# Layer 3's experts with 640 fixed rows each, in tiles of 256, 256 and 128, and one weight load per expert

### What does this kernel compute?

```python
cap = int(N * K * CF / E)                      # 2048 * 2 * 1.25 / 8 = 640
logits = x @ Wg.T
top_v, top_i = jax.lax.top_k(logits, K)
gates = jax.nn.softmax(top_v, axis=-1)
flat_e = top_i.reshape(N * K)
...
onehot = jax.nn.one_hot(flat_e, E, dtype=jnp.int32)
pos = jnp.cumsum(onehot, axis=0) - 1
pos_f = jnp.take_along_axis(pos, flat_e[:, None], axis=1)[:, 0]
keep = pos_f < cap
pos_safe = jnp.where(keep, pos_f, cap)
exp_batches = jnp.zeros((E, cap, d), x.dtype).at[flat_e, pos_safe].set(x[tok], mode='drop')
h = jnp.einsum('ecd,edf->ecf', exp_batches, W1)        # W1: 8 x 256 x 1024
inp, gate = jnp.split(h, 2, axis=-1)
h = jax.nn.gelu(inp, approximate=False) * gate
exp_out = jnp.einsum('eci,eid->ecd', h, W2)            # W2: 8 x 512 x 256
gathered = exp_out[flat_e, jnp.minimum(pos_safe, cap - 1)]
contrib = jnp.where(keep, gates_f, 0.0)[:, None] * gathered
out = jax.ops.segment_sum(contrib, tok, num_segments=N)
```

### What was edited?

Layer 3 gives each of its 8 experts a fixed range of 640 rows (5 units of 128), taken as two tiles of 256 (F) and one of 128 (H): 24 tiles, 40 units of 128 rows, instead of 23 tiles and 46 units. An expert's place is a constant, so the count of tiles for each expert, their running sum and the list of each tile's expert are no longer worked out in layer 3. SyncE loads the weights by plain DMAs, once for each expert: the first two ahead of the wait for the scatters, once layer 3's attention has finished its scores and values, and each later one after the store of the last tile that used the slot. The loops over the tiles have a period of six tiles in layer 3 (two experts) and of two, as before, in layers 1 and 2. `wviews(layer, ws)` takes the slot by expert. The buffers `xrows` and `yrows` have 5632 rows instead of 5888.

```diff
-TILES = {n: (TOPK * TOK + e * (GT - 1)) // GT for n, e in ROUTED.items()}
+TILES = {1: "F" * 22, 2: "F" * 19, 3: "FFH" * 8}
+PERIOD = {1: 2, 2: 2, 3: 6}
...
 # routing_dve
-            link(dve.memset(small8[:, :, :], 0.0))
             if layer == 3:
-                link(dve.tensor_scalar(tot[:, 0:n], rank[:, TT, 0:n], float(CAP), None, ALU.min))
+                link(dve.tensor_scalar(small8[:, 0, :], tileno[:, 0:8], float(CAP), -1.0, ALU.mult, ALU.add))
+                link(dve.tensor_tensor(slot_f[:, :, 0:n], rank[:, 0:TT, 0:n],
+                                       small8[:, 0, 0:n].unsqueeze(1).broadcast_to([P, TT, n]), ALU.add))
             else:
...
+                slots_dve(dve, layer, n, link)      # lines 1402 to 1431 of before, for layers 1 and 2
...
 # moe_loop
-            pairs = (nt - ahead) // 2
-            with eng.Fori(start, pairs) as i:
-                for s in range(2):
-                    body(i, s, True)
+            per, nt = PERIOD[layer], NT[layer]
+            times = (nt - ahead) // per
...
+            with eng.Fori(1 if start else 0, times) as i:
+                for j in range(per):
+                    body(i, j, True)
...
 # moe_sp
+            def weights3(i, c):
+
+                src = a["f3r"].rearrange("(e p) n -> e p n", p=P)
+                e = i * 2 + c
+                src = src[e] if isinstance(e, int) else src[bass.ds(e, 1)].squeeze(0)
+                sp.dma_start(wslot[c][:, 0:WROW[3]], src).then_inc(moe.w3[c], 16)
+
+            def body(i, j, more):
                 if more:
-                    load(i + 1, s)
-                sp.wait_ge(moe.y, i * 2 + (tb + s + 3))
-                sp.dma_start(tiles_of(yrows, i, s), YO[:, s, :, :]).then_inc(moe.ys[s], 16)
+                    load(i, j + 2)
+                sp.wait_ge(moe.y, i * per + (tb + j + 3))
+                n = width_of(layer, i, j)
+                sp.dma_start(tile_rows(yrows, layer, i, j), YO[:, j % 2, 0:n, :]).then_inc(moe.ys[j % 2], 16)
+                if layer == 3 and j % 3 == 2 and not (isinstance(i, int) and i == ROUTED[3] // 2 - 1):
+                    weights3(i + 1, j // 3)
+            if layer == 3:
+
+                sp.wait_ge(att[3].s, BATCH * NH + 1)
+                sp.wait_ge(att[3].v, BATCH * TPB)
+                for c in range(2):
+                    weights3(0, c)
             sp.wait_ge(moe.sc, 16 * TOPK * TT * layer)
...
 # moe_pool: GpSimd fetches weights in layers 1 and 2 only
-            for s in range(2):
-                if layer == 1 and s == 1 or layer == 2:
...
-            moe_loop(pool, layer, weights, start=1)
+            if layer != 3:
+                for s in range(2):
...
 # moe_pe (gelu, product, copies and the result's copy are cut to tok or units in the same way)
-                pe.wait_ge(moe.w[s], i * 16 + 16 * (p_base(layer, s) + 1))
+                s, units = j % 2, width_of(layer, i, j)
+                tok = units * P
+                ws = j // 3 if layer == 3 else s
+                g, u, d = wviews(layer, ws)
+                if layer != 3:
+                    pe.wait_ge(moe.w[ws], slot_count(layer, i, j, ws))
+                elif j % 3 == 0:
+                    pe.wait_ge(moe.w3[ws], i * 16 + 16)
...
-                            mm = pe.matmul(psum[0:w, bank + n % 2, 0:GT], wv[:, kc, k * P:k * P + w], XT[:, s, kc, :],
+                            mm = pe.matmul(psum[0:w, bank + bk, 0:tok], wv[:, kc, k * P:k * P + w], XT[:, s, kc, 0:tok],
                                            start=(kc == 0), stop=(kc == DC - 1))
...
-                for t in range(GTT):
+                for t in range(units):
                     for k in range(nf):
```

More of the change, by code:

```diff
@@ L63, with first_unit @@
 GTT = GT // P
-TILES = {n: (TOPK * TOK + e * (GT - 1)) // GT for n, e in ROUTED.items()}
-MAXT = max(TILES.values())
+TILES = {1: "F" * 22, 2: "F" * 19, 3: "FFH" * 8}
+PERIOD = {1: 2, 2: 2, 3: 6}
+FULLS = {n: TILES[n].count("F") for n in TILES}
+HALVES = {n: TILES[n].count("H") for n in TILES}
+NT = {n: len(TILES[n]) for n in TILES}
+UNITS = {n: 2 * FULLS[n] + HALVES[n] for n in TILES}
+MAXT = max(NT[1], NT[2])
+XROWS = P * max(UNITS.values())
+assert UNITS[3] * P == ROUTED[3] * CAP
+for _n in (1, 2):
+    assert (UNITS[_n] >= (TOPK * TOK + ROUTED[_n] * (P - 1)) // P and HALVES[_n] >= ROUTED[_n]
+            or NT[_n] >= (TOPK * TOK + ROUTED[_n] * (GT - 1)) // GT)
+def first_unit(layer):
+    units, full, half = [], 0, 0
+    for w, kind in enumerate(TILES[layer]):
+        if layer == 3:
+            units.append(w // 3 * 5 + w % 3 * 2)
+        else:
+            units.append(2 * full if kind == "F" else 2 * FULLS[layer] + half)
+        full, half = full + (kind == "F"), half + (kind == "H")
+    return units
+UNIT = {n: first_unit(n) for n in TILES}
 WROW = {1: 2 * DC * 704 + F1 * D, 2: DC * 1024 + F2 * D + F2 + D, 3: DC * 1024 + F3 * D}
@@ L130, in build @@
         rank = Pf[:, 1296:1432].rearrange("p (t e) -> p t e", e=WE)
[L131 to L139, removed]
+        cmp_t = Pf[:, 1432:1560].rearrange("p (e k) -> p e k", e=2 * WE)
+        cmp_w = Pf[:, 1432:1432 + MAXT * WE].rearrange("p (w e) -> p w e", e=WE)
+        small8 = Pf[:, 1624:1704].rearrange("p (i e) -> p i e", e=WE)
+        tile_f = Pf[:, 1704:1704 + 3 * MAXT].rearrange("p (i w) -> p i w", i=3)
+        tok_f = Pf[:, 1784:1848].rearrange("p (i t) -> p i t", i=4)
+        gate2 = Pf[:, 1848:1880].rearrange("p (i t) -> p i t", i=2)
+        s_idx = Pf[:, 1880:1912].bitcast(U32).rearrange("p (i t) -> p i t", i=2)
+        g_idx = Pf[:, 1912:1944].bitcast(U32).rearrange("p (i t) -> p i t", i=2)
+        w_idx = Pf[:, 1976:1976 + MAXT].bitcast(U32)
         w_now = Pf[:, 1948:1950].bitcast(U32)
@@ L192, in build @@
         zeros = Wo.rearrange("p c n -> p (c n)")[:, 0:D]
-        xrows = nc.dram_tensor("xrows", (MAXT * GT, D), F32).ap()
-        yrows = nc.dram_tensor("yrows", (MAXT * GT, D), F32).ap()
+        xrows = nc.dram_tensor("xrows", (XROWS, D), F32).ap()
+        yrows = nc.dram_tensor("yrows", (XROWS, D), F32).ap()
         parts = nc.dram_tensor("parts", (2, 2 * PARTS, 8, 16, DC * SEQ), BF16).ap()
         ld_x, ld_ctx, ld_small = sem("ld_x"), sem("ld_ctx"), sem("ld_small")
-        ld_att = [sem(f"ld_att{i}") for i in range(4)]
+        ld_att = {i: sem(f"ld_att{i}") for i in range(1, 4)}
         ld_wo = sem("ld_wo")
@@ L244, in __init__ @@
             def __init__(s, n):
-                s.lg, s.init = sem(f"f{n}_logits"), sem(f"f{n}_init")
+                s.lg = sem(f"f{n}_logits")
                 if n == 3:
                     return
+                s.init = sem(f"f{n}_init")
                 s.w = [sem(f"f{n}_w{i}") for i in range(SHARED[n])]
@@ L1318, in build, with slots_dve @@
         steps = [0]
+        def slots_dve(dve, layer, n, link):
+            tot, ntl, base, base2_ = (small8[:, i, :] for i in range(4))
+            link(dve.memset(small8[:, 0:4, :], 0.0))
+            link(dve.tensor_copy(tot[:, 0:n], rank[:, TT, 0:n]))
+            link(dve.scalar_tensor_tensor(
+                out=cmp_t[:, 0:WE, :], in0=tileno[:, 0:8].unsqueeze(1).broadcast_to([P, WE, 8]), scalar=float(GT),
+                in1=tot.unsqueeze(2).broadcast_to([P, WE, 8]), op0=ALU.mult, op1=ALU.is_lt))
+            link(dve.tensor_reduce(ntl, cmp_t[:, 0:WE, :], AX.X, ALU.add))
+            link(dve.tensor_copy(base[:, 1:WE], ntl[:, 0:WE - 1]))
+            src, dst = base, base2_
+            for d in (1, 2, 4):
+                dve.tensor_copy(dst[:, 0:d], src[:, 0:d]).then_inc(chain, 1)
+                steps[0] += 1
+                link(dve.tensor_tensor(dst[:, d:], src[:, d:], src[:, 0:WE - d], ALU.add))
+                src, dst = dst, src
+            first = src
+            nt = NT[layer]
+            link(dve.tensor_tensor(cmp_w[:, 0:nt, 0:n], first[:, 0:n].unsqueeze(1).broadcast_to([P, nt, n]),
+                                   tileno[:, 0:nt].unsqueeze(2).broadcast_to([P, nt, n]), ALU.is_le))
+            link(dve.tensor_reduce(tile_f[:, 0, 0:nt], cmp_w[:, 0:nt, 0:n], AX.X, ALU.add))
+            link(dve.tensor_scalar(tile_f[:, 0, 0:nt], tile_f[:, 0, 0:nt], float(P), nrow[:, 0:1], ALU.mult, ALU.add))
+            link(dve.tensor_copy(w_idx[:, 0:nt], tile_f[:, 0, 0:nt]))
+            link(dve.tensor_scalar(first, first, float(GT), -1.0, ALU.mult, ALU.add))
+            link(dve.tensor_tensor(slot_f[:, :, 0:n], rank[:, 0:TT, 0:n],
+                                   first[:, 0:n].unsqueeze(1).broadcast_to([P, TT, n]), ALU.add))
         def routing_dve(dve, layer, n):
@@ L1400, in routing_dve @@
             dve.sem_inc(pfx, 1)
-            tot, ntl, base, base2_ = (small8[:, i, :] for i in range(4))
-            link(dve.memset(small8[:, :, :], 0.0))
             if layer == 3:
-                link(dve.tensor_scalar(tot[:, 0:n], rank[:, TT, 0:n], float(CAP), None, ALU.min))
-            else:
[L1406 to L1431, removed]
```

(169 more changed lines are left out.)

19 lines of the change are left out of this document (4 added, 15 removed).

### What did one profiled run look like?

One profiled execution on the slowest core, in us unless ns is written; L12 is line 12 of the kernel. 1 busy time (PEld: TensorE's weight loads), 2 busy tenths in 40 slices (PEclk: granted clock), 3 DMA queues, 4 the chain that ended last, 5 costly groups with the idle time before them and its releaser, 6 DMA issues.

```text
span 2772.8 us, 39639 instructions
## 1 busy us (share of the span) xinstructions
PE 2347.5 (85%) x12748; PEld 1713.0 (62%) x12748; DVE 1081.0 (39%) x3397; ACT 966.0 (35%) x2245; POOL 648.2 (23%) x855
## 2 busy tenths in 40 slices
PE   3997697899999939999987799999996699539992
PEld 2664365457777726666665566688883266438882
DVE  5886565312112144545455410100016577502222
ACT  2884475111111114544445212122223287202220
POOL 2861582400000040000000040000005276041014
PEclk7998797899999969999999799999998799669996
DMA  6780782204444440000000210055542475035554
GB/s 138 125 173 17 119 133 56 82 19 155 163 182 172 155 141 1 1 1 1 0 1 1 80 69 33 0 195 184 193 149 61 68 124 82 3 139 191 202 182 125
DMA packets 134378, 271.29 MB, mean 98 GB/s; under 512 B 14096, under 2 KB 118588, under 8 KB 125696
## 3 DMA queue, kind: packets, MB, share of 16 engines
q1 hardware_dynamic: 115840, 117.65, 19.5%
q0 software_dynamic: 18432, 152.33, 14.8%
HBM read 214.04 MB, written 56.36 MB: 98 GB/s over the span
## 4 chain that ended last, share of the span: by engine, by line
PE 69%; DVE 7%; DMA 6%; POOL 6%; issue 6%; ACT 5%; SPq 1%; DVEq 0%; POOLq 0%; ACTq 0%
PE psum L1727 17%; PE psum L1738 12%; PE psum L1538 7%; PE psum L1552 6%; PE psum L1027 3%; PE psum L1072 2%; PE psum L1139 2%; PE psum L563 2%; DMA arena<-yrows,Srow 2%; PE psum L1087 2%; PE psum L623 2%; POOL arena L1697 2%; PE psum L873 2%; PE psum L1020 2%; PE psum L595 1%
## 5 line engine op out<-in xcount | busy, mean ns | idle before, releaser
L1727 PE MATMUL psum<-arena 128*128 128x256 f32 x2224 | 498.0, 383 | 5.4 <-DMA arena<-in_f3r,Srow 3.4
L1727 PEld LDWEIGHTS psum<-arena 128*128 128x128 f32 x2224 | 418.3, 191 | 77.1 <-issue 14.3
L1738 PE MATMUL psum<-arena 128*128 128x256 f32 x1504 | 348.2, 384 | 0.0
L1738 PEld LDWEIGHTS psum<-arena 128*128 128x128 f32 x1504 | 275.6, 190 | 54.2 <-issue 22.2
L1793 DVE TENSOR_TENSOR arena<-arena,psum 128x256 f32<-128x256 f32 x224 | 94.4, 421 | 480.5 <-ACT arena L1771 480.5
L523 DVE CUSTOM_DVE_ANT_0 Srow<-psum,biasL 128x256 f32<-128x256 f32 (+1 forms) x640 | 222.1, 394 | 129.1 <-PE psum L506 124.8
L576 ACT ACTIVATE PTb<-psum 128x512 f32<-128x512 f32 (+1 forms) x384 | 213.1, 560 | 94.8 <-PE psum L563 92.0
L1680 POOL COPY Srow<-Srow 128x1 uint32 (+1 forms) x64 | 11.8, 184 | 933.5 <-ACT arena L1752 484.6
L563 PE MATMUL psum<-ident,Srow 128*128 128x128 f32 x1408 | 224.8, 280 | 3.4 <-ACT PTb L576 2.1
L506 PE MATMUL psum<-arena 96*128 96x256 bf16 (+1 forms) x768 | 148.2, 278 | 75.3 <-DMA arena<-parts 71.7
L1771 ACT ACTIVATE arena<-psum 128x256 f32<-128x256 f32 x224 | 85.6, 382 | 345.6 <-PE psum L1727 331.3
(11 more groups left out here) (265 smaller groups left out, 3261.1 us busy)
## 6 DMA issues: line engine op xcount, KB each, us to landing
arena<-parts SPq DMA_DIRECT2D x288, 128.0 KB, 5.9
arena<-xrows SPq DMA_DIRECT2D x64, 256.0 KB, 2.8
yrows<-arena SPq DMA_DIRECT2D x64, 256.0 KB, 2.1
parts<-HT SPq DMA_DIRECT2D x32, 384.0 KB, 3.1
parts<-arena SPq DMA_DIRECT2D x16, 384.0 KB, 3.2
xrows<-arena SPq DMA_DIRECT2D x1, 5888.0 KB, 22.3
arena<-in_f2s SPq DMA_DIRECT2D x2, 2180.0 KB, 10.9
arena<-in_w SPq DMA_DIRECT2D x6, 512.0 KB, 4.1
```

Of the source, the lines that this page charges most:

```text
L1727: mm = pe.matmul(psum[0:w, bank + n % 2, 0:GT], wv[:, kc, k * P:k * P + w], XT[:, s, kc, :], start=(kc == 0), stop=(kc == DC - 1))
L1738: mm = pe.matmul(psum[:, 4 + s, t * D:(t + 1) * D], hidT[0:w, k, t * P:(t + 1) * P], d[0:w, k, :], start=(k == 0), stop=(k == nf - 1))
```

### How fast was the old version?

| what | value |
|---|---|
| time, median of 3 runs (lowest to highest) | 2779.03 us (2774.97 to 2779.30) |
| the profiled execution: its own time / its span | 2774.57 us / 2772.8 us |
| PE busy, whole span | 2347.5 us, 85% |
| layer 3's logits on PE end, routing on DVE begins | at 2404.86 us |
| 32 scatters on POOL | 2423.18 to 2463.87 us |
| first weight load of layer 3's experts, issue to landing | 7.29 us from 2464.94 us |
| the 23 tiles on PE, first product to last | 2472.44 to 2723.28 us |
| PE busy and granted clock, 2500 to 2550 us | 50.00 of 50 us, 1.00 |
| the same, 2400 to 2450 us | 5.99 of 50 us, 0.50 |
| last store, gathers and additions | 2723.3 us to the end |

### What was predicted before the run?

TensorE was taken to bound the kernel where the change acts. Gains of 32 + 3.1 + 2.2 + 0.3 = 37.6 us, against small losses in small tiles and longer loop bodies, gave 2742 us, between 2736 and 2752.

### Did it help?

New time over old: 0.9843, so faster.

| | before | after |
|---|---|---|
| first comparison, median (lowest to highest) | 2777.0 us (2774.22 to 2779.3) | 2733.25 us (2731.25 to 2735.24) |
| ratio, with its 95% interval | | 0.9843 [0.9826, 0.986] |
| span of the profiled execution | 2772.8 us | 2729.5 us |
| layer 3's routing begins on VectorE | 2404.86 us | 2395.89 us |
| from there to the first scatter | 18.32 us | 15.22 us |

The median fell by 43.75 us, and the span of the profiled pair by 43.3 us. In that pair the last five rows hold 367.94 us before and 333.63 us after, 34.3 us less. The other 9.0 us stand ahead of layer 3's routing. There TensorE runs 11548 instructions in both kernels; the change touches little more than the size of the row buffers, the form of the loops of layers 1 and 2, and the first two weight loads, which SyncE issues at 2355.90 us.

What follows compares the result with a forecast made beforehand.

Steps and rivals of the forecast that it cites:

- The tiles: Layer 3's tiles on TensorE: 23 tiles at 248.6 us become 16 full and 8 small ones at 217 us, 32 us less.
- Weight loads as the limit of narrow products: Small tiles' first products: at 191 ns a weight load a small tile takes 8.2 us, the gain shrinks to about 16 us.
- The routing's chain: Layer 3, ahead of the scatters: VectorE drops 3.1 us of a serial chain.
- The weights loaded early: Layer 3's first product: it had waited for its weights after its rows were ready; loaded long before, 2.2 us go.
- The way to slower: SyncE's queue: weight loads hold up row loads, TensorE waits some 8 us at six experts, 48 us, 2790 us; chance of slower 0.02.
- The end: Last tile of layer 3: its copy and store, half as large, give perhaps 0.3 us.
- The step that failed: Whole kernel: gain of 37.6 us, against a few tenths each for gelu and product and longer loop bodies, gives 2742 us.

### Why the prediction held in its mechanism and missed with its range

The main cause of the measured outcome is TensorE's work in layer 3's tiles. 40 units of 128 rows instead of 46 took 220.28 us from the first product to the end of the last instead of 250.82, 30.5 us less, in stretches where TensorE sits idle for 0.5 us in all before (waiting for one tile's weights) and not at all after. With the 128-row tiles made full and all else of the change kept (48 units), the stretch took 262.00 us and the gain was gone (2773.72 us against 2769.77 for the kernel before, ratio 1.0016).

**The tiles, 32 us forecast.** Right. The forecast priced each of the 32 instructions of a narrow tile's first products at the pace of a 128-column transpose, 0.11 us; measured 0.113. One expert took 27.18 us where 2 x 10.81 + 5.5 = 27.1 was forecast. The profiled pair gave 30.5 us and not 32 mostly because the first tile's first products took 10.19 us instead of 8.61: the granted clock over them was 0.70 after and 0.83 before. In second traces of both kernels the stretches took 252.49 and 218.67 us, so the mean of the pairs is 32.2 us.

**Weight loads as the limit of narrow products, the weaker outcome that was named.** At 191 ns for each load a small tile would have taken 8.2 us. It took 5.8: loads shown as 190 ns each hide behind product instructions that follow each other every 113 ns.

**The routing's chain, 3.1 us forecast.** Right: 18.32 us became 15.22.

**The weights loaded early, 2.2 us forecast.** Right: from the last scatter to the first product 8.57 us became 6.09, 2.5 us less. With SyncE's first two weight loads moved behind the scatters and the first row loads, it was 11.47 us, 5.4 us more.

**The way to slower, SyncE's weight load holding up the row loads.** Half of it is real: the row load behind it lands after 6.0 to 6.7 us instead of 1.9 to 2.1. The wait of TensorE behind it is not, as the rows are needed some 16 us after the load is issued.

**The end, 0.3 us gained by forecast.** Wrong in sign: from the last product to the end took 49.54 us before and 51.26 after, 1.7 us more. Copy and store of the last tile gained less than 0.1 us up to the first gather. The loss stands after the last addition: it ended at 2769.47 us of 2772.8 before and at 2724.46 of 2729.5 after, 3.3 us against 5.1. In the trace's record of GpSimd's sequencer a closing drain ends 4.5 to 4.6 us after the last gather in the three traces of kernels in which GpSimd loads layer 3's weights, and 8.0 us after it in the five traces of kernels in which SyncE does; there it is the last thing that the end waits for. Why the drain is longer was not tried.

**The step that failed** is the one from the gain to the time: 2779.0 us less 37.6 with a few us of losses, as if everything ahead of the change stayed where the one trace had it: that part stood in the sum at nothing, without a reason. The measured median lies 8.8 us under the forecast of 2742: 2.0 us because the kernel before stood at 2777.0 in the comparison and not at 2779.0, and 6.7 us because the gain was 43.75 us and not 37. In the profiled pair the parts gave 2.7 us less than 37, and the stretch ahead of the routing 9.0 us that no term had. The single parts were right within 2 us (together 34.3 us in the profiled pair from the routing on, 36.0 on the mean of two pairs), but the part that the change does not touch was not a constant. The routing began at 2404.86 and 2394.62 us in two traces of the kernel before, at 2395.89 and 2396.66 us in two of the changed one, and between 2399.6 and 2401.2 us in three variants of the changed kernel and in the kernel before with 22 tiles. TensorE's time at the lower granted clock (0.50, 1.2 GHz) ahead of it was 339 and 294 us, 297 and 314 us, and 314 to 322 us. The latest start has the most of it and the earliest the least, though not in strict order: 314 us goes with 2396.7 us once and with 2401.2 us once. In the two traces of the kernel before, TensorE was busy for 177.3 and 143.9 us of it. At full clock these would have taken half, so the 33.4 us between them make 16.7 us of busy time, an estimate; TensorE's whole busy time there differs by 16.9 us. That the clock makes the difference in TensorE's time is thus measured; why of these 16.9 us 10.2 reach the start of the routing was not followed up.

The first comparison gave 43.75 us, ratio 0.9843, and a second one of the very same kernels 33.9 us, 2736.45 against 2770.3 us, ratio 0.9879 [0.9857, 0.9901]. With the old buffer sizes in the changed kernel it was 38.8 us, ratio 0.9864 [0.9847, 0.9881]. The parts, 34 to 36 us, are what the second comparison gave and less than the first. 2736.45 us would have been inside the range of 2736 to 2752 us and 2733.25 is not; the middle, 2742, was too high in both. For 9.0 us of the first profiled pair the place is known: ahead of the change. For the executions without a trace it is not.

The clock's part is also what the Trainium skill says in "TensorE: Matmul & The Clock Gate", section "What's actually happening": activity releases the throttle, and "the same kernel measures 6, 11, or 14 cold-MMs depending on the HAM phase at kernel start" (products at the lower clock). These traces agree in kind: 8.61 and 8.97 us, 10.19 and 8.59 us for the first tile's first products in pairs of traces of one kernel. The page goes on to put the ramp penalty below 1% of a typical kernel. This kernel does not agree: from the 143.9 and 177.3 us that TensorE was busy at the lower clock ahead of the routing, an estimate of the penalty is half of them, 72 and 89 us, 2.6 and 3.2% of the span. And the spread between the two traces, 10.2 us, is over a quarter of the gain that was to be forecast.

### What carries over to other kernels?

Where TensorE never idles, count the rows that it streams: cutting padding (46 units of 128 rows to 40) paid in full, while moving and thinning weight loads that were already hidden paid 2.5 us at the start, where TensorE had waited for the first of them. Before a forecast of a time, and not of a difference, ask how far the untouched part moves by itself: in a kernel that goes into the low clock some twenty times (19 to 22 ahead of the routing) it was 10 us between two traces of one program, so a range of a few microseconds about the sum of the parts was too narrow. Price a narrow product by the pace of a run of such instructions in the chain, not by the mean duration of one.

### What did the runs show of the hardware that was not expected?

A float32 product is two instructions, each with its own 128 x 128 weight load. Over 128 columns one such instruction follows the last every 113 ns at full clock, and over 256 columns every 216 ns, though single loads are shown as 190 ns long and single instructions as 277 and 379 ns. GpSimd's closing drain ended 8.0 us after its last gather in the kernels in which it issued no DMA between the last scatter and the first gather, 227 us and more, and 4.5 us after it where it issued weight loads in between; that the pause is the cause is only a guess. A row load of 128 KB issued behind a weight load of 1536 KB landed after 6.0 to 6.7 us, and after 1.9 and 2.1 us with none ahead of it. Two traces of one program differed by 10.2 us in a stretch of 2400 us, with 339 and 294 us of it at half clock.
